# The dt stage on packed rows, with stores of two chunks, and the spectrum product and sum as one DVE instruction

**Trace summary.** How to read it: one execution, slowest core, us unless ns; L and a number is a source line. 1 busy time by engine, 2 the same in 40 slices (tenths; PEclk the granted TensorE clock), 3 DMA queues, 4 the chain that set the end, 5 groups by cost and what they waited for, 6 DMA issues and landing times. The chain is left out here.

```text
span 29092.3 us, 294366 instructions
## 1 busy us (share of the span) xinstructions
PE 21390.3 (74%) x72027; PEld 10831.9 (37%) x72027; DVE 23430.2 (81%) x21722; ACT 12870.6 (44%) x17367; POOL 17329.9 (60%) x9508
## 2 busy tenths in 40 slices
PE   6888897444577777777777777777777098778778
PEld 2333343111233333333333333333333033574575
DVE  7778503887899999999999999999999452576486
ACT  2222413555444444444444444444444065346346
POOL 1222002444699999999999999999999030033033
PEclk9999998777899999999999999999999599878878
DMA  1000544444788888888888888888888962325335
GB/s 38 14 14 14 110 107 114 137 137 136 176 198 200 196 198 199 196 197 199 196 197 199 197 197 199 196 198 200 198 196 194 227 172 72 91 65 86 93 67 85
DMA packets 2335760, 4295.22 MB, mean 148 GB/s; under 512 B 900535, under 2 KB 1347800, under 8 KB 2288763
## 3 DMA queue, kind: packets, MB, share of 16 engines
q1 hardware_dynamic: 2301530, 4149.25, 63.7%
q10 hardware_dynamic: 33024, 134.89, 1.4%
HBM read 3494.71 MB, written 788.91 MB: 147 GB/s over the span
## 5 line engine op out<-in xcount | busy, mean ns | idle before, releaser
L1454 POOL TENSOR_TENSOR scan_c_then_hc<-scan_h,scan_c_then_hc 128x784 f32<-128x784 f32 x6144 | 11216.6, 1850 | 622.3 <-DVE scan_h L1423 615.7
L1311 PE MATMUL scan_psY<-scan_c_then_hc,scan_ident 128*128 128x512 f32 (+1 forms) x24576 | 9001.9, 499 | 11.0 <-ACT scan_y L1368 9.6
L1423 DVE TENSOR_TENSOR_SCAN scan_h<-scan_da,scan_h,scan_psB 128x784 f32<-128x784 f32 x3456 | 6241.1, 1834 | 0.0
L1358 ACT ACTIVATE scan_da<-scan_dt,scan_at 128x784 f32<-128x784 f32 x4608 | 4352.0, 944 | 3847.2 <-DVE scan_h L1423 3847.2
L1311 PEld LDWEIGHTS scan_psY<-scan_c_then_hc,scan_ident 128*128 128x128 f32 x24576 | 4401.9, 193 | 3724.2 <-issue 3046.6
L1298 PE MATMUL scan_psB<-scan_brow,scan_sel 96*128 96x512 bf16 (+1 forms) x12288 | 2899.6, 338 | 3786.4 <-DVE scan_h L1423 3566.4
L1404 DVE TENSOR_TENSOR scan_psB<-scan_u,scan_psB 128x784 f32<-128x784 f32 x4608 | 4296.7, 962 | 296.8 <-PE scan_psB L1298 246.8
L1446 POOL TENSOR_TENSOR scan_b_then_db<-scan_u,scan_b_then_db 128x784 f32<-128x784 f32 x1536 | 2845.1, 1852 | 445.6 <-ACT scan_b_then_db L1346 445.2
L1298 PEld LDWEIGHTS scan_psB<-scan_brow,scan_sel 96*128 96x128 bf16 x12288 | 845.4, 98 | 5812.7 <-DVE scan_h L1423 5320.4
L2102 POOL TENSOR_TENSOR spectrum_both<-spectrum_t 96x896 f32<-96x896 f32 (+2 forms) x256 | 674.9, 2636 | 3272.3 <-DVE spectrum_t L2120 3272.3
L1346 ACT ACTIVATE scan_b_then_db<-scan_psB 128x784 f32<-128x784 f32 x1536 | 1266.2, 824 | 2732.7 <-PE scan_psB L1298 2456.8
(11 more groups left out here) (245 smaller groups left out, 28525.8 us busy)
## 6 DMA issues: line engine op xcount, KB each, us to landing
scan_c_then_hc<-c_rows SPq DMA_DIRECT2D x3072, 784.0 KB, 9.1
scan_dt<-dt SPq DMA_DIRECT2D x384, 392.0 KB
scan_u<-u SPq DMA_DIRECT2D x384, 392.0 KB
dt<-dt_dt SPq DMA_DIRECT2D x224, 448.0 KB, 2.7
u<-dt_u SPq DMA_DIRECT2D x224, 448.0 KB, 2.7
spectrum_y<-first_step SPq DMA_DIRECT2D x64, 1218.0 KB
y<-scan_y ACTq DMA_DIRECT2D x192, 392.0 KB, 8.6
scan_brow<-b_rows SPq DMA_DIRECT2D x384, 147.0 KB
```

The source lines that it names most:

```text
L1311: mm = pe.matmul(psY[:, lo:hi], ident[:], hc[:, i % CR, lo:hi], start=n == 0 and d == 0, stop=n == NS - 1)
L1358: act.activation(out, dt[d][:, t0:t0 + SC], ACT.Exp, bias=0.0, scale=at[d][:, n:n + 1]).then_inc(da_ready, 1)
L1423: dve.tensor_tensor_scan(h[:, n, way], decay[:, way], db[:, way], 0.0 if c == 0 else h[:, n, last:last + 1], ALU.mult, ALU.add).then_inc(h ...
L1454: pool.tensor_tensor(c, h[:, n], c, ALU.mult).then_inc(hc_ready, 1)
```

**Timings so far.**

| | before |
|---|---|
| median of 3 runs | 29082.47 us (29074.43 to 29094.88) |
| profiled execution, its own time | 29094.04 us |
| its span in the trace | 29092.3 us |
| granted TensorE clock, mean | 0.909 |
| busy: PE, PEld, DVE, ACT, POOL | 74%, 37%, 81%, 44%, 60% |
| DMA, mean over the span | 148 GB/s |

**Computes.**

```python
# layer 1: K = 4 orders, D_INNER = 192, N = 16, DT_RANK = 6, L = 3136
xs = jnp.stack([x_hw, x_wh, x_hw[..., ::-1], x_wh[..., ::-1]], axis=1)
x_dbl = jnp.einsum('bkdl,kcd->bkcl', xs, x_proj_w)
dt_raw, Bs, Cs = jnp.split(x_dbl, [DT_RANK, DT_RANK + N], axis=2)
dts = jax.nn.softplus(jnp.einsum('bkrl,kdr->bkdl', dt_raw, dt_proj_w) + dt_proj_b[None, :, :, None])
A = -jnp.exp(A_log)
def step(h, inp):
    x_t, dt_t, B_t, C_t = inp
    dA = jnp.exp(dt_t[..., None] * A)
    h = dA * h + (dt_t * x_t)[..., None] * B_t[:, :, None, :]
    return (h, jnp.einsum('bkdn,bkn->bkd', h, C_t))
...
# layers 2 and 3: hidden width 192
X = jnp.fft.fft(h, axis=1, norm='ortho')
xr = jax.nn.relu(X.real * rd - X.imag * idg + rb)
xi = jax.nn.relu(X.imag * rd + X.real * idg + ib)
y = jnp.fft.ifft(xr + 1j * xi, axis=1, norm='ortho').real.astype(jnp.float32)
```

**Modification.** In the dt phase POOL has no work any more. The bias of the dt projection becomes a 39th row of the projected rows, held at one (`one_row` is a column that is 1 in row 38), so max(t, 0) is taken by DVE straight from PSUM in the instruction that adds the logarithm; |t| is one ScalarE instruction for three tiles; 1 + e goes from DVE to ScalarE; the correction is written over e and subtracted by DVE. The 32 rows of Bs and Cs are stored as fp32; once for each image ScalarE's queue loads the rows of Bs back as 128 partitions of 1568 columns, and they are split into three pieces there by two ScalarE copies and two DVE subtractions. The rings of raw, dt and u hold pairs of chunks, which are stored together, and the SP queue follows its own `pipeline` with raw 9 chunks behind the first step, dt and u 13, and the pieces 28. The scan phase reads Cs out of the new tensor. In the spectrum phase sum and difference are each made by four DVE instructions that multiply from PSUM and add ScalarE's product; the DVE products and the POOL sum are gone. Removed lines can be read in full in the kernel above.

```diff
+    PAIR = 2 * CH
+    RR, DR, UR = 4, 4, 2
+    HALF = L // 2
...
+        def place(m, ring):
+            c = m % NCH
+            return c // 2 % ring, slice(c % 2 * CH, c % 2 * CH + CH)
+        def stores_before(b, m, ring):
+            kk, c = divmod(m, NCH)
+            return 4 // ring * (2 * b + kk) + c // 2 // ring
+        def completes(m):
+            c = m % NCH
+            return c % 2 == 1 or c == NCH - 1
+        def span(m):
+            c = m % NCH
+            lo = c // 2 * PAIR
+            return slice(lo, (c + 1) * CH), slice(0, (c + 1) * CH - lo)
...
-            def load(b, s):
+            def load(b, s, i, m):
+                if m > 0:
+                    return
                 sp.wait_ge(x_psum, room(b * M + M - 1, 2 * M))
                 sp.wait_ge(u_ready, room(b * M + M - 1, 2 * M))
                 sp.dma_start(x[s][:, 0], xc_dram[0:128, :, b, :]).then_inc(xl[s], 16)
                 for k in range(2):
                     sp.dma_start(x[s][64 * k:64 * k + 64, 1], xc_dram[128:DI, :, b, :]).then_inc(xl[s], 16)
-            def store(b, s):
...
+            def store_raw(b, s, i, m):
+                if not completes(m):
+                    return
+                r, (t, part) = place(m, RR)[0], span(m)
+                sp.wait_ge(raw_ready, after(b * M + m))
+                for d in range(2):
+                    sp.dma_start(bc_dram[b, d, m // NCH, :, t], raw[64 * d:64 * d + 2 * NS, r, part]).then_inc(raw_stored[r], 16)
+            def store(b, s, i, m):
+                if not completes(m):
+                    return
+                kk, (t, part) = m // NCH, span(m)
+                for ready, buf, r, dram, done in ((dt_ready, dt, place(m, DR)[0], dt_dram, dt_stored), (u_ready, u, place(m, UR)[0], u_dram, u_stored)):
+                    sp.wait_ge(ready, after(b * M + m))
+                    sp.dma_start(dram[b, 2 * kk, :, :, t].rearrange("d p l -> p d l"), buf[:, r, 0:2, part]).then_inc(done[r], 16)
                     for d in range(2):
-                        sp.dma_start(c_dram[b, d, kk, :, t], raw[64 * d + NS:64 * d + 2 * NS, r]).then_inc(c_stored[r], 16)
...
+                        sp.dma_start(dram[b, 1, d, 64 * kk:64 * kk + 64, t], buf[64 * d:64 * d + 64, r, 2, part]).then_inc(done[r], 16)
+            def store_pieces(b, s, i, m):
+                if m > 0:
+                    return
+                sp.wait_ge(lo_ready, after(b))
+                for d in range(2):
+                    for f in range(3):
+                        sp.dma_start(b_dram[b, d, 32 * f:32 * f + 32].rearrange("r (g l) -> (r g) l", g=2), pieces[64 * d:64 * d + 64, f]).then_inc(b_stored, 16)
+            pipeline(sp, B, [(0, load), (9, store_raw), (13, store), (28, store_pieces)], M)
...
             def dt_proj(b, s, i, m):
                 q = b * M + m
+                r, half = place(m, RR)
                 pe.wait_ge(raw_ready, after(q))
-                pe.wait_ge(pos_ready, room(q, 2))
+                pe.wait_ge(dt_ready, room(q, 2))
                 for t in range(3):
-                    mm = pe.matmul(psT[:, m % 2, t, 0:CH], wdt[:, m // NCH, t], raw[:, place(s, m, R)], start=True, stop=True)
+                    mm = pe.matmul(psT[:, m % 2, t, 0:CH], wdt[:, m // NCH, t], raw[:, r, half], start=True, stop=True)
                 mm.then_inc(t_psum, 1)
             pipeline(pe, B, [(0, x_proj), (1, dt_proj)], M)
...
             def project(b, s, i, m):
                 q = b * M + m
-                r = place(s, m, R)
+                r, half = place(m, RR)
                 act.wait_ge(x_psum, after(q))
-                act.wait_ge(t_psum, room(q, R))
...
+                act.wait_ge(t_psum, room(q, 2 * RR - 1))
+                if m % NCH % 2 == 0:
+                    act.wait_ge(raw_stored[r], 32 * stores_before(b, m, RR) + 32)
+                act.activation(raw[:, r, half], psX[:, m % 2, 0:CH], ACT.Identity, bias=one_row[:]).then_inc(raw_ready, 1)
+            def magnitude(b, s, i, m):
                 q = b * M + m
-                bias = lambda t: bdt[:, m // NCH * 3 + t:m // NCH * 3 + t + 1]
                 act.wait_ge(t_psum, after(q))
+                act.wait_ge(log1p_ready, room(q, 2))
+                act.activation(e[:, m % 2], psT[:, m % 2, :, 0:CH], ACT.Abs).then_inc(abs_ready, 1)
+            def exponential(b, s, i, m):
+                act.wait_ge(abs_ready, after(b * M + m))
+                act.activation(e[:, m % 2], e[:, m % 2], ACT.Exp, scale=-1.0).then_inc(exp_ready, 1)
+            def plus_one(b, s, i, m):
+                q = b * M + m
+                act.wait_ge(exp_ready, after(q))
                 act.wait_ge(lost_ready, room(q, 2))
-                for t in range(3):
...
+                act.wait_ge(ln_ready, room(q, 2))
+                act.activation(w1[:, m % 2], e[:, m % 2], ACT.Identity, bias=one[:]).then_inc(w1_ready, 1)
             def log(b, s, i, m):
                 q = b * M + m
                 act.wait_ge(w1_ready, after(q))
-                act.wait_ge(dt_ready, room(q, R))
-                act.activation(ln[:, place(s, m, R)], w1[:, m % 2], ACT.Ln).then_inc(ln_ready, 1)
-            pipeline(act, B, [(0, project), (1, parts), (0, high), (2, log)], M)
+                act.wait_ge(dt_ready, room(q, 2))
+                act.activation(ln[:, m % 2], w1[:, m % 2], ACT.Ln).then_inc(ln_ready, 1)
+            def load_packed(b, s, i, m):
+                if m > 0:
+                    return
+                for r in range(RR):
+                    act.wait_ge(raw_stored[r], 64 * b + 96)
+                act.wait_ge(lo_ready, room(b, 1))
+                for d in range(2):
+                    for kk in range(2):
+                        q = 64 * d + 32 * kk
+                        act.dma_start(packed[q:q + 32], bc_dram[b, d, kk, 0:NS].rearrange("n (g l) -> (n g) l", g=2)).then_inc(packed_loaded, 16)
+            def high(b, s, i, m):
+                if m > 0:
+                    return
+                act.wait_ge(packed_loaded, 64 * b + 64)
+                act.wait_ge(b_stored, 96 * b + 96)
+                act.activation(pieces[:, 0], packed[:], ACT.Copy).then_inc(hi_ready, 1)
+            def middle(b, s, i, m):
+                if m > 0:
+                    return
+                act.wait_ge(rest_ready, after(b))
+                act.activation(pieces[:, 1], packed[:], ACT.Copy).then_inc(mid_ready, 1)
+            pipeline(act, B, [(2, log), (1, magnitude), (0, project), (1, exponential), (16, load_packed), (18, high), (20, middle), (1, plus_one)], M)
...
-            def split(b, s, i, m):
...
             def rounding(b, s, i, m):
                 q = b * M + m
                 v.wait_ge(w1_ready, after(q))
-                v.wait_ge(log1p_ready, room(q, 2))
-                v.scalar_tensor_tensor(lost[:, m % 2], w1[:, m % 2], -1.0, e[:, m % 2], ALU.add, ALU.subtract).then_inc(lost_ready, 1)
+                v.scalar_tensor_tensor(e[:, m % 2], w1[:, m % 2], -1.0, e[:, m % 2], ALU.add, ALU.subtract).then_inc(lost_ready, 1)
+            def log1p(b, s, i, m):
+                q = b * M + m
+                v.wait_ge(ln_ready, after(q))
+                v.wait_ge(lost_ready, after(q))
+                v.tensor_tensor(ln[:, m % 2], ln[:, m % 2], e[:, m % 2], ALU.subtract).then_inc(log1p_ready, 1)
             def softplus(b, s, i, m):
                 q = b * M + m
-                r = place(s, m, R)
+                r, half = place(m, DR)
                 v.wait_ge(log1p_ready, after(q))
-                v.wait_ge(u_ready, room(q, R))
-                v.wait_ge(dt_stored[r], 48 * earlier(i, s, m, R) + 48)
-                v.tensor_tensor(dt[:, r], ln[:, r], pos[:, r], ALU.add).then_inc(dt_ready, 1)
-            def times_x(b, s, i, m):
+                v.wait_ge(u_ready, room(q, 2 * DR - 1))
+                if m % NCH % 2 == 0:
+                    v.wait_ge(dt_stored[r], 48 * stores_before(b, m, DR) + 48)
+                v.scalar_tensor_tensor(dt[:, r, :, half], psT[:, m % 2, :, 0:CH], 0.0, ln[:, m % 2], ALU.max, ALU.add).then_inc(dt_ready, 1)
+            def times_x(b, s, i, m, both):
                 q = b * M + m
                 kk, c = divmod(m, NCH)
-                if m == 0:
...
+                (r, half), (rd, _) = place(m, UR), place(m, DR)
+                xo = lambda j: order(x[s][:, j], kk, c)
+                rows = lambda a: a.rearrange("p (h w) -> p h w", h=8)
+                if both:
+                    if m == 0:
+                        v.wait_ge(xl[s], landed(i, 3))
+                    v.wait_ge(dt_ready, after(q))
+                    if m % NCH % 2 == 0:
+                        v.wait_ge(u_stored[r], 48 * stores_before(b, m, UR) + 48)
+                    for t in range(2):
+                        v.tensor_tensor(rows(u[:, r, t, half]), rows(dt[:, rd, t, half]), xo(0), ALU.mult)
+                else:
```

(82 more changed lines are left out.)

110 lines of the change are left out of this document (10 added, 100 removed).

**Effect.** New time over old: 0.9605, so faster.

| | before | after |
|---|---|---|
| median | 29088.68 us (4 runs, 29074.43 to 29112.68) | 27931.39 us (4 runs, 27917.74 to 27990.15) |
| ratio, 95% interval | | 0.9605 (0.9589 to 0.9622) |
| span of the profiled execution | 29092.3 us | 27988.2 us |
| dt and selection phases, from the first load of the dt phase to the scan's first load of its selection tile | 2893.5 us | 2035.6 us |
| from there to layer 2 | 17010.5 us | 17035.4 us |

The profiled span is 1104 us shorter: 858 us in the dt phase, 293 us in the two spectrum phases, and 47 us given back elsewhere, in parts that have the same instructions. It was the slowest of the four executions after the change, 59 us above their median; the medians lie 1157 us apart.

What follows compares the result with a forecast made beforehand. It took a loop through the SP queue's store order to bound the dt phase, with no engine full. 29082 - 1100 (dt phase) - 130 (spectrum phases) = 27850 us, range 27600 to 28200; faster 0.95.

Steps and rivals of the forecast that it cites:

- cutting this loop: dt phase: raw rows go out ahead of dt and u, ending ScalarE's 1328 us wait for C rows; about 1100 us saved.
- part was waiting for POOL: dt phase, DVE: the correction's 2.2 us and much of u's 1.25 us look like waiting for POOL, which is gone.
- 7.7 us a chunk: dt phase: pace after the change, 1725 us plus 70 us for fill and loads of x, about 1100 us saved.
- 13 to 15 us: dt phase: time of the two-chunk loop from softplus freeing PSUM through projection, Abs, Exp, plus one, Ln and two sums.
- 0.5 us a group: Spectrum phases: saving for each of 256 groups, 130 us in all, kept small because TensorE is nearly full.
- longer than what they replace by 0.7 us: Spectrum phases: DVE's products and difference become eight instructions, about 0.7 us longer.
- The scan read the same bytes: Scan phase: it reads the same bytes, so no term for it entered the sum.
- The forecast's rival: Slower case: queued loads stop every image, 13.5 us a chunk, 0.3 us more a group, about 29300 us; chance of slower 0.02.

**Why the prediction was right, and which of its terms were not.**

The forecast was 27850 us, and 27931 us was measured, inside the range of 27600 to 28200 us. Its sign and its main cause held, but two terms of its sum were wrong in opposite directions: the dt phase gave 858 us where about 1100 us were forecast, the spectrum phases 293 us where 130 us were. That the number came out so near is in part luck: one term was about 240 us too large and the other about 160 us too small.

**Main cause.** The dt phase, 2893 us before, was bound by the order of one queue: ScalarE waited 1328 us in all to overwrite a ring of four chunks, since the C rows of a chunk were stored only behind dt and u of the one before, and the first ones of an image also behind the load of the next x. Put alone into the kernel before, a new order of the queue brought that wait to 94 us, the phase to 2424 us and the program from 29104 to 28620 us (0.9833, 0.9817 to 0.9850). That is 469 of the phase's 858 us, the largest part shown by a run of its own, and the step of the prediction that cutting this loop is what counts was right. What it did not name is the load: in 14 images the first C rows kept ScalarE waiting 19 to 31 us each, behind a load whose issue alone held the queue for 11 us, and by the spacing of the softplus this cost 269 us, more than half of the 469 us (an estimate; no run moved the load alone).

**The rest of the dt phase.** The prediction said that of DVE's times for the correction (2.2 us) and for a product of u (1.25 us) part was waiting for POOL. They are 1.55 and 0.81 us now, and DVE's work fell from 10.2 to 6.9 us a chunk (2294 and 1545 us for 224 chunks), through POOL's leaving and through the work moved off DVE. With one subtraction put back on POOL, the two products of u beside it went from 805 to 1743 ns each, but the phase took only 74 us more. The Trainium skill's page "SBUF — State Buffer", section "Who interferes with whom", says that a DVE instruction with two SBUF inputs contends with a GpSimd instruction that reads SBUF; the trace agrees, as u's product has two and was slowed. It also says that one with at most one such input, outside the two-port modes, doesn't; no run here shows that, since the softplus pass, which reads PSUM and SBUF, waits for POOL's subtraction and never ran beside it. Storing one chunk at a time in place of two cost 90 us, and DVE waited 85 us longer for the stores of u. The remainder, some 225 us if the parts add up (858 - 469 - 74 - 90), was not separated: the Relu passes that ScalarE no longer makes, the split once for each image in place of 14 times, and the second pass that left POOL all go with it.

**The term that was too large: 7.7 us a chunk.** Starts of the softplus were 8.75 us apart (first 4798.0, last 6749.3 us, 223 steps; 12.57 us before). With the 14 chunks of an image numbered from 0, the pace away from the steps that start at chunks 2 to 7 was 7.9 us, near the forecast; there two chunks (the loop in which a softplus frees the PSUM buffer for the projection two chunks on) took 14.4 to 16.8 us where 13 to 15 us were forecast, so the loop as such was undersized by little. Those six steps took 13 us more for each image than at that pace, 208 us in all, nearly the missing 240 us. The prediction put the once-per-image split into the engines' loads but not into the pace, as if the loop had room for it. It hasn't: ScalarE's four issues of the reload, 4.0 us an image in the mean, and its two copies of 1.5 us stand in its fixed order ahead of the step "plus one" that the loop waits for. Without reload and split the phase took 134 us less. The load of x was not the main part: read in rows of 12.5 KB, its second and third issue fell from 5.5 to 0.56 us each on the SP queue and the phase by 31 us. The slow step from chunk 4 to 5 (14.6 us; 14.5 us without the split, 12.1 us with x in long rows) is explained in part. DVE waits in it for a store of u: 38 us over the phase, 78 us without the split, which fits that the step got no shorter then, and 2 us with x in long rows. In the timeline the load of the next x holds the SP queue for 11 us shortly before and the raw rows behind it for 5 us more, so the stores of u go out late; their order around that load was not tried by itself. Why the step still takes 12.1 us with that wait gone stays open.

**The term that was too small: 0.5 us a group in the spectrum.** It was 293 us for 256 groups, 1.14 us; by the four other kernels with the same spectrum code it is 274 to 360 us, more than twice the 130 us forecast in any of them. The prediction kept it small because TensorE was nearly full. It was busy 660 of 869 us in the first of these phases, and that time was no fixed load, as it fell to 589 us with the change. The prediction had the fused DVE products longer than what they replace by 0.7 us and left the combination's gain without a number. In fact they were 8 x 0.416 = 3.33 us against 4 x 0.415 + 1.00 = 2.66 us, so 0.67 us longer as said, and the combination's first half fell from 2.27 to 0.59 us. DVE's stretch from ScalarE's product to the end of the combination thus went from 5.5 to 4.5 us, and POOL's 2.6 us are out of the relu's way. With the sum unfused on DVE and POOL idle, the two phases took 1616 us, against 1716 us before and 1423 us after: POOL's leaving alone is worth 99 us, the fused instruction 194 us (175 to 261 us by the four other kernels). Ahead of that run the reverse had been expected.

Part of the gain is TensorE's clock, which the prediction left out. The first spectrum phase had a granted clock of 0.74 before, 0.76 with the sum unfused and 0.83 after. Before and after (length, then busy time and count of PE, PEld, DVE, ACT and POOL, the granted clock, the DMA share, GB/s):

```profile
25292.00:26161.00 869.00, 660.22 (x4614) 642.58 (x4615) 699.73 (x1021) 379.96 (x767) 337.44 (x128) 0.74 0.30 64
```

```profile
24474.00:25195.00 721.00, 588.59 (x4640) 574.07 (x4640) 529.88 (x1408) 373.33 (x768) 0.00 (x0) 0.83 0.37 78
```

TensorE's own busy time fell from 660 to 589 us for the same matmuls: it waited less for the combination (418 us before and 256 us after over both phases) and ran less of the time at the lower of its two clocks. From unfused to fused, DVE's stretch shortens by 0.34 us a group (87 us for 256) and TensorE's busy time by 99 us over both phases; their sum is near the 194 us, which fits but isn't a proof. The page "TensorE: Matmul & The Clock Gate" of the Trainium skill, section "What's actually happening", says that the gate lets through half or all of the pulses by how busy TensorE has recently been. The trace agrees: the granted clock rose from 0.74 to 0.83 as the waits shrank.

**What held.** The scan read the same bytes from another tensor at no cost to be seen: 17010.5 us before and 17035.4 us after, where four other kernels with the new tensor had 17011 to 17023 us (the one without the split, where Bs is zero, 16969 us). The forecast's rival, stalls in each image that make 13.5 us a chunk, was the right kind of fault at a far smaller size: 13 us an image, not 5.8 us for each chunk above the pace forecast.

**What to carry to other kernels.**

Where a ring waits for a transfer, see what the queue must issue ahead of that transfer; giving early data, and the next image's load, their own places in the queue was worth 469 us here with no instruction made faster. When the loop that is left runs through fixed orders on several engines, add once-per-image work to the pace in full and not to an engine's idle time: about 11 us of it in each image cost 8 us. For an instruction that TensorE waits for, count the clock too: less waiting also makes its matmuls faster.

**What the runs showed of the hardware that was not expected.**

- Stores with rows of 3584 bytes in place of 1792 did not make the DMA engines' work shorter. In the dt phase their own time was 1488 us with 458,619 packets (stores of one chunk) and 1481 us with 364,608 packets (stores of two); the gain of 90 us came with fewer issues and shorter waits. The load of x in rows of 12.5 KB in place of 224 bytes did shorten it, to 1323 us (0.66 of 2005 us).
- The issue of a load with 3584 rows of 224 bytes (64 partitions) held the SP queue for 5.5 us (median), and one of the same bytes in rows of 12.5 KB for 0.56 us.
- A DVE multiply and add that reads PSUM, a scalar column and SBUF took 439 ns for 96 x 224, as long as the multiply alone (437 ns).
- The same spectrum code, in ten executions of the phase (two in each of five kernels that share it), took 659 to 725 us at a granted clock of 0.89 to 0.81: with the same instructions such a phase varies by a tenth, and the clock with it.
